# A graph-attention kernel: destination query rows one to a partition on 128 partitions, and two PSUM banks for the keys

### What does this kernel compute?

```python
h = jnp.maximum(_layernorm(x, axis=-1), 0.0)
q = (h @ Wq.T + bq).reshape(N, 8, 16)
k = (edge_attr @ Wk.T + bk).reshape(-1, 8, 16)
v = (h @ Wv.T + bv).reshape(N, 8, 16)
qs, qd = (q[src], q[dst])
in_m = jnp.sum(qs * k, axis=-1)
out_m = jnp.sum(qd * k, axis=-1)
diag_m = jnp.sum(qs * qd, axis=-1)
att = jnp.power(distance, lam)
score = (_segment_softmax(in_m * SCALE, dst, N) + _segment_softmax(out_m * SCALE, dst, N)
         + _segment_softmax(diag_m * SCALE, dst, N)) * att
o = jax.ops.segment_sum(score[..., None] * v[dst], dst, num_segments=N)
out = x + leaky_relu(o.reshape(N, 128) @ Wo.T + bo, 0.1)
```

### What does the change do?

Each window of 128 q rows is loaded with one row (512 bytes) to a partition on all 128 partitions; the bytes are the same. One matmul with 128 rows picks a tile's rows, in place of two accumulated ones with 64 rows. The mask keys have one copy per edge in place of two, are broadcast to 128 partitions by one transfer of 512 KB in place of two of 256 KB to 64 partitions each, and are compared with the partition's number. `qd_ps` takes one bank, and `k_ps` two, so that the keys of a group may be computed while those of the group before are still being read. Two small places at the end of the edge pass that follow the new shapes are cut from the diff.

```diff
@@ -40,9 +40,6 @@
 GRP = 4
 NG = SUP // GRP
 QUAD = 4
-SLOT = 2
-WIDE = GRP // SLOT
-KP = P // SLOT
 RING = 2 * NG
 A = 3
 CH = A * H
...
@@ -68,7 +65,7 @@
 def gnn_kernel(nc, x, idx, dst_rows, dst_prev, dst_first, tile_first, ea, dist, wqvT, bqv, wkT, bk, woT, bo, lam,
                ident_in, iota_in, ramp_in, node_in, heads_in, out):
     q_tab = nc.dram_tensor("q_tab", (NPAD + P, F), F32, kind="Internal").ap()
-    near_tab = nc.dram_tensor("near_tab", (NSUP * SLOT, NCH, WIDE * NG, SLOT, P), BF16, kind="Internal").ap()
+    near_tab = nc.dram_tensor("near_tab", (NSUP, NCH, SUP, P), BF16, kind="Internal").ap()
     v_tab = nc.dram_tensor("v_tab", (NPAD, F), F32, kind="Internal").ap()
     pa_tab = nc.dram_tensor("pa_tab", (P, NCH, (A + 1) * W1), F32, kind="Internal").ap()
     state = nc.dram_tensor("state", (EPAD, ROW), F32, kind="Internal").ap()
...
@@ -160,7 +157,7 @@
         bqv_sb = sb("bqv_sb", [P, 2 * F])
         zeros = sb("zeros", [P, F])
         rel = sb("rel", [P, T])
-        near = sb("near", [P, NCH, SLOT, P], BF16)
+        near = sb("near", [P, NCH, P], BF16)
         nfirst = sb("nfirst", [P, 4])
         at_i = sb("at_i", [P, 2], I32)
         at_f = sb("at_f", [P, 3])
...
@@ -258,17 +255,16 @@
                 store(k, k % 2)
             sp.wait_ge(zeros_ready, 1)
             sp.dma_start(q_tab[NPAD:NPAD + P, :], zeros[:, :]).then_inc(zeros_out, 16)
-            sp.wait_ge(near_ready, SLOT)
-            for a in range(NSUP * SLOT):
-                sp.dma_start(near_tab.rearrange("a c m s i -> a m c (s i)")[a],
-                             near[a * WIDE * NG:(a + 1) * WIDE * NG, :, :, :].rearrange("p c s i -> p c (s i)")
+            sp.wait_ge(near_ready, 1)
+            for a in range(NSUP):
+                sp.dma_start(near_tab.rearrange("a c m i -> a m c i")[a], near[a * SUP:(a + 1) * SUP, :, :]
                              ).then_inc(near_out, 16)
             sp.wait_ge(pa_ready, 3)
             for a in range(A - 1):
                 sp.dma_start(pa_tab[:, :, a * W1:(a + 1) * W1], pa[:, :, 0, :]).then_inc(pa_out, 16)
             sp.dma_start(pa_tab[:, :, (A - 1) * W1:], pa[:, :, :, :].rearrange("p c k i -> p c (k i)")
                          ).then_inc(pa_out, 16)
-            sp.wait_ge(near_out, 16 * NSUP * SLOT)
+            sp.wait_ge(near_out, 16 * NSUP)
             sp.wait_ge(pa_out, 16 * A)
             sp.wait_ge(zeros_out, 16)
             for b in range(2):
...
@@ -381,8 +377,7 @@
                                     dst_f[:, ::P].unsqueeze(2).to_broadcast([P, NCH, P]), ALU.subtract
                                     ).then_inc(pool_step, 1)
             pool.wait_ge(pool_step, 2)
-            for j in range(SLOT):
-                nc.gpsimd.tensor_scalar(near[:, :, j, :], by_chunk(rel[:, :]), float(j), None, ALU.subtract).then_inc(near_ready, 1)
+            nc.gpsimd.tensor_copy(near[:, :, :], by_chunk(rel[:, :])).then_inc(near_ready, 1)
             batch(0)
             batch(1)
             for m in range(2, NB):
...
@@ -556,10 +551,10 @@
 
         ea_sb = sb("ea_sb", [P, QUAD, SUP * P])
         idx_sb = sb("idx_sb", [P, QUAD, SUP], I32)
-        near_sb = sb("near_sb", [P, QUAD, WIDE * NG, SLOT * P], BF16)
+        near_sb = sb("near_sb", [P, QUAD, SUP, P], BF16)
         picked = sb("picked", [P, 2])
         pa_sb = sb("pa_sb", [P, QUAD, A + 1, W1])
-        window = sb("window", [P, RING, WIDE, SLOT, F])
+        window = sb("window", [P, RING, GRP, F])
         onehot = sb("onehot", [P, 2, GRP * P])
         qsrc = sb("qsrc", [P, RING, GRP, F])
         kq = sb("kq", [P, 2, 2, GRP * P])
...
@@ -592,8 +587,8 @@
         cfac = sb("cfac", [P, 2, CH])
         part = sb("part", [P, 2, 2, CH])
         fixed = sb("fixed", [P, 3, CH])
-        k_ps = psum("k_ps", [P, GRP * P])
-        qd_ps = psum("qd_ps", [P, SLOT, 2 * WIDE, P])
+        k_ps = psum("k_ps", [P, 2, GRP * P])
+        qd_ps = psum("qd_ps", [P, GRP * P])
         qs_ps = psum("qs_ps", [P, 2, GRP * P])
         max_ps = psum("max_ps", [P, A, W1])
         lg_ps = psum("lg_ps", [P, 4 * P])
...
@@ -665,10 +660,6 @@
 
             return (NG * q + m) % RING, (NG * q + m) // RING
 
-        def by_half(tile):
-
-            return tile.rearrange("p (h w i) -> p h w i", h=SLOT, w=WIDE)
-
         def scanned(h, q):
 
             return None if isinstance(h, int) and QUAD * h + q < 1 else QUAD * h + q - 1
...
@@ -681,11 +672,9 @@
                 sp.dma_start(idx_sb[:, q, :], idx[bass.ds(u, 1), :, :].rearrange("a p n -> (a p) n")
                              ).then_inc(idx_in[q], 16)
                 need(sp, onehot_ready, NG * (u - QUAD + 1))
-                for half in range(SLOT):
-                    sp.dma_start(near_sb[half * KP:(half + 1) * KP, q, :, :].rearrange("p m i -> p (m i)"),
-                                 near_tab[bass.ds(u % NSUP * SLOT + half, 1), bass.ds(u // NSUP, 1), :, :, :].rearrange(
-                                     "a c m s i -> (a c) (m s i)").to_broadcast([KP, WIDE * NG * SLOT * P])
-                                 ).then_inc(near_in[q], 16)
+                sp.dma_start(near_sb[:, q, :, :].rearrange("p m i -> p (m i)"),
+                             near_tab[bass.ds(u % NSUP, 1), bass.ds(u // NSUP, 1), :, :].rearrange(
+                                 "a c m i -> (a c) (m i)").to_broadcast([P, SUP * P])).then_inc(near_in[q], 16)
                 need(sp, k_ready, NG * (u - QUAD + 1))
                 sp.dma_start(ea_sb[:, q, :], ea[bass.ds(u, 1), :, :].rearrange("a p n -> (a p) n")
                              ).then_inc(ea_in[q], 16)
...
@@ -696,10 +685,7 @@
                         min_val=0, max_val=N, skip_runtime_bounds_check_because="dst is a node's number")
                     need(sp, qd_ready, NG * u + g - RING + 1)
                     for j in range(GRP):
-                        half, w = j // WIDE, j % WIDE
-                        sp.dma_start(window[half * KP:(half + 1) * KP, r, w, :, :],
-                                     q_tab[bass.ds(base[j], P), :].rearrange("(p s) f -> p s f", s=SLOT)
-                                     ).then_inc(window_in[r], 16)
+                        sp.dma_start(window[:, r, j, :], q_tab[bass.ds(base[j], P), :]).then_inc(window_in[r], 16)
 
                 need(sp, weighted_ready, u - QUAD + 1)
                 sp.dma_start(pa_sb[:, q, :, :].rearrange("p k i -> p (k i)"),
...
@@ -763,8 +749,8 @@
                 p, g = (q + m // NG) % QUAD, m % NG
                 if g == 0:
                     pe.wait_ge(ea_in[p], 16 * (h + (q + m // NG) // QUAD + 1))
-                need(pe, kd_ready, n)
-                nc.tensor.matmul(k_ps[:, :], wk_sb[:, :], ea_sb[:, p, g * GRP * P:(g + 1) * GRP * P],
+                need(pe, kd_ready, n - 1)
+                nc.tensor.matmul(k_ps[:, m % 2, :], wk_sb[:, :], ea_sb[:, p, g * GRP * P:(g + 1) * GRP * P],
                                  start=True, stop=True).then_inc(k_ready, 1)
 
             def pick(h, q, m):
...
@@ -773,12 +759,9 @@
                 pe.wait_ge(window_in[r], 16 * GRP * (2 * h + w + 1))
                 need(pe, qd_copied, n)
                 pe.wait_ge(onehot_ready, n + 1)
-                for w_, s in itertools.product(range(WIDE), range(SLOT)):
-                    for half in range(SLOT):
-                        k = slice(half * KP, (half + 1) * KP)
-                        at = (w_ * SLOT + s) * P
-                        t = nc.tensor.matmul(qd_ps[:, half, w_, :], window[k, r, w_, s, :],
-                                             onehot[k, m % 2, at:at + P], start=s == 0, stop=s == SLOT - 1)
+                for j in range(GRP):
+                    at = slice(j * P, (j + 1) * P)
+                    t = nc.tensor.matmul(qd_ps[:, at], window[:, r, j, :], onehot[:, m % 2, at], start=True, stop=True)
                 t.then_inc(qd_ready, 1)
 
             def turn(h, q, m):
...
@@ -843,13 +826,13 @@
                 n = NG * (QUAD * h + q) + m
                 act.wait_ge(k_ready, n + 1)
                 need(act, prods_ready, n - 1)
-                nc.scalar.activation(kq[:, m % 2, 0, :], k_ps[:, :], ACT.Identity, bias=bk_col[:, 0:1]
+                nc.scalar.activation(kq[:, m % 2, 0, :], k_ps[:, m % 2, :], ACT.Identity, bias=bk_col[:, 0:1]
                                      ).then_inc(k_copied, 1)
 
             def take_qd(h, q, m):
                 n = NG * (QUAD * h + q) + m
                 act.wait_ge(qd_ready, n + 1)
-                nc.scalar.copy(by_half(kq[:, m % 2, 1, :]), qd_ps[:, :, 0:WIDE, :]).then_inc(qd_copied, 1)
+                nc.scalar.copy(kq[:, m % 2, 1, :], qd_ps[:, :]).then_inc(qd_copied, 1)
 
             def take_logits(v):
                 act.wait_ge(heads_summed, NG * (v + 1))
...
@@ -936,10 +919,10 @@
                 n = NG * (QUAD * h + q) + m
                 p, g = (q + m // NG) % QUAD, m % NG
                 if g == 0:
-                    dve.wait_ge(near_in[p], 16 * SLOT * (h + (q + m // NG) // QUAD + 1))
```

(19 more changed lines are left out.)

### Where does the old version spend its time?

The page is one execution under the profiler, slowest core; times in us unless marked ns, Lnnn a source line. Parts: engine busy times, 40 slices in busy tenths (PEclk is TensorE's granted clock), DMA queues, the critical chain, the costliest instruction groups (busy, mean ns, idle before and its releaser), DMA issues. The chain is left out here.

```text
span 2518.4 us, 49521 instructions
## 1 busy us (share of the span) xinstructions
PE 1886.7 (75%) x14038; PEld 1081.3 (43%) x14038; DVE 1739.6 (69%) x2901; ACT 921.6 (37%) x1915; POOL 1822.5 (72%) x1874
## 2 busy tenths in 40 slices
PE   4617788888888787888787888878788878885244
PEld 3504444444444444444444444444444444443233
DVE  7745766677767777777676777667677777776355
ACT  3412333444334433444343343434344434343000
POOL 6767777777777777777777777777777777773563
PEclk8758999899889998999898898999899989998555
DMA  5568887788878887888787978788788887882344
GB/s 180 199 166 230 249 221 219 219 228 229 220 216 220 243 226 218 229 226 229 208 228 214 245 218 221 216 221 227 212 232 220 240 228 221 222 222 80 93 134 139
DMA packets 290944, 529.35 MB, mean 210 GB/s; under 512 B 82297, under 2 KB 196601, under 8 KB 277482
## 3 DMA queue, kind: packets, MB, share of 16 engines
q1 hardware_dynamic: 214186, 340.89, 48.6%
q0 software_dynamic: 59616, 119.35, 20.4%
q10 hardware_dynamic: 16992, 67.77, 6.9%
HBM read 442.73 MB, written 85.00 MB: 210 GB/s over the span
## 5 line engine op out<-in xcount | busy, mean ns | idle before, releaser
L728 POOL DMA_INDIRECT qsrc<-q_tab,idx_sb x1664 | 1603.2, 963 | 517.8 <-issue 497.1
L951 DVE SCALAR_TENSOR_TENSOR prod<-k_ps,bk_col,kq 128x512 f32<-128x512 f32 x416 | 309.8, 745 | 589.1 <-PE lg_ps L757 554.0
L852 ACT COPY kq<-qd_ps 128x512 f32<-128x512 f32 x416 | 243.6, 586 | 964.1 <-PE qd_ps L780 893.2
L767 PE MATMUL k_ps<-ea_sb,wk_sb 128*128 128x512 f32 x832 | 513.1, 701 | 79.0 <-DMA ea_sb<-in_ea 59.6
L780 PE MATMUL qd_ps<-onehot,window 64*128 64x128 f32 x6656 | 540.1, 307 | 0.0
L790 PE MATMUL qs_ps<-ident,qsrc 128*128 128x128 f32 x1664 | 290.4, 301 | 319.0 <-DMA qsrc<-q_tab,idx_sb 300.9
L955 DVE TENSOR_TENSOR prod<-qs_ps,kq 128x1024 f32<-128x1024 f32 x416 | 505.2, 1214 | 0.0
L780 PEld LDWEIGHTS qd_ps<-onehot,window 64*128 64x128 f32 x6656 | 454.2, 208 | 79.5 <-issue 76.7
L790 PEld LDWEIGHTS qs_ps<-ident,qsrc 128*128 128x128 f32 x1664 | 188.3, 149 | 590.3 <-issue 487.3
L846 ACT ACTIVATE kq<-k_ps,bk_col 128x512 f32<-128x512 f32 x416 | 285.9, 687 | 303.8 <-PE k_ps L767 293.7
L757 PE MATMUL lg_ps<-prod,heads 128*32 128x384 f32 x3328 | 361.8, 507 | 1.5 <-DVE prod L955 1.5
(11 more groups left out here) (148 smaller groups left out, 1080.6 us busy)
## 6 DMA issues: line engine op xcount, KB each, us to landing
ea_sb<-in_ea SPq DMA_DIRECT2D x104, 1024.0 KB
window<-q_tab SPq DMA_DIRECT2D x1664, 64.0 KB
state<-rows ACTq DMA_DIRECT2D x104, 576.0 KB
near_sb<-near_tab SPq DMA_DIRECT2D x208, 256.0 KB
pa_sb<-pa_tab SPq DMA_DIRECT2D x104, 258.0 KB
qsrc<-q_tab,idx_sb POOLq DMA_INDIRECT x1664
xs<-in_x SPq DMA_DIRECT2D x28, 448.0 KB, 4.6
q_tab<-qs SPq DMA_DIRECT2D x14, 448.0 KB, 2.7
```

Source lines behind the costliest of these rows:

```text
L728: pool.indirect_dma_start(out=qsrc[:, r, j, :], out_offset=None, in_=q_tab, in_offset=bass.IndirectOffsetOnAxis(ap=idx_sb[:, q, g * GRP + ...
L767: nc.tensor.matmul(k_ps[:, :], wk_sb[:, :], ea_sb[:, p, g * GRP * P:(g + 1) * GRP * P], start=True, stop=True).then_inc(k_ready, 1)
L852: nc.scalar.copy(by_half(kq[:, m % 2, 1, :]), qd_ps[:, :, 0:WIDE, :]).then_inc(qd_copied, 1)
L951: nc.vector.scalar_tensor_tensor(out=prod[:, g % 2, 2, :], in0=k_ps[:, :], scalar=bk_col[:, 0:1], in1=kq[:, g % 2, 1, :], op0=ALU.add, op1 ...
```

### What were the times without the change?

| what | before |
|---|---|
| median of 3 runs | 2523.53 us |
| the profiled execution's own time | 2520.17 us |
| its span in the profile | 2518.4 us |
| granted TensorE clock, mean | 0.872 |
| PE busy | 1886.7 us (75%) |
| VectorE busy | 1739.6 us (69%) |
| ScalarE busy | 921.6 us (37%) |
| GpSimd busy | 1822.5 us (72%) |
| DMA packets, bytes | 290944, 529.35 MB |

### What was expected?

The prediction took GpSimd's issue of 1,664 indirect DMAs (2121 us) to bound the edge pass, with the DMA nearly full. No gain plus a 60 us stall, 2523 + 60, gave about 2583 us, stated as 2580 us, range 2512 to 2690 us.

### Faster or slower?

The edit hardly moved the run time (-0.15%).

The change makes next to no difference: over 34 runs each the median is 2517.91 us after and 2520.84 us before, a ratio of 0.9985 with a 95% interval of 0.9979 to 0.9991. That is 0.15% less, outside the noise but too little to matter. The profiled execution after took 2512.17 us (span 2510.3 us); the two profiled executions lie further apart (8 us) than the medians (2.9 us).

A forecast was written before the change was run, and what follows sets the result against it.

The forecast's parts named there:

- GpSimd sets the pace: Edge pass: GpSimd's 1,664 indirect DMAs, 1603.2 us busy plus 517.8 us before them, together 2121 us, hardly ever wait.
- shorter TensorE work earns nothing: Edge pass: shorter picks (540.1 us busy before) and a second bank of the keys shorten non-limiting work, so no credit.
- the price of the added packets: Edge-pass window loads: 106,496 added packets at 43 ns each, 4.6 ms of one engine or 287 us of all 16.
- a straight line through the mean packets of two DMA queues: Line through q1 and q10 packets, giving an estimated 43 ns a packet plus 0.030 ns a byte.
- a DMA share of 0.96 as the point where things land late: Edge pass: added packets lift the DMA share from 0.82 to about 0.96, so windows and source rows land late.
- The forecast stall of 60 us: Edge pass: TensorE waits for late loads and GpSimd begins to wait too, about 3% of the pass, 60 us.

### Why the prediction missed

It forecast 2580 us, slower with a chance of 0.60, and gave a time within 0.3% a chance of 0.28; the kernel stayed where it was, to 0.15%.

**The main cause of the outcome.** GpSimd issues the 1,664 gathers of source rows one after the other, 0.94 us each and 0.30 us between, in both kernels alike. That took 2121 us before (1603.2 busy and 517.8 idle, nearly all of it plain issue) and 2109 us after, nearly all of the edge pass. It is shown and not only argued: with one gather in four left out, 520 us of issue, the kernel after fell by 480 us to 2038.3 us; with half of the windows left out instead it took 2512.5 us, no different from the 2517.9 us of the full kernel, whose runs spread from 2512.3 to 2524.3 us. That also sets the DMA aside: the left-out gathers were 27 MB, the left-out windows 55 MB. The change touches no gather, so the time stayed: 2520.8 to 2517.9 us.

**Right: GpSimd sets the pace, and shorter TensorE work earns nothing.** TensorE's busy time fell from 656 to 616 us of 800 and came back as waiting: its wait for gathered rows rose from 300.9 to 480.7 us. Its granted clock, 1 at the level of 2.4 GHz and 0.5 at 1.2 GHz, fell too, from 0.92 to 0.87 on average. In the kernel before the picks of a group took 2.08 us after a wait of 5 us, and 1.16 us with TensorE busy just before; after the change these were 1.91 and 1.06 us. So more waiting also gave part of the saved work back. The second bank removed 19 us of waits of the key matmul for VectorE, and putting the keys back in one bank left 2518.2 us.

**Wrong: the price of the added packets.** The step was a straight line through the mean packets of two DMA queues, SyncE's loads and ScalarE's stores (91 ns at 1,592 bytes, 164 ns at 3,988 bytes), whose intercept of 43 ns was taken for the fixed cost of a packet; it priced a packet of 512 bytes at 59 ns, one of 1,024 bytes at 74 ns, and the change at +4.6 ms of engine time. Leaving out half of the windows gave 30 ns for a packet of 512 bytes. The packet of 1,024 bytes follows as an estimate: with the keys in half transfers, as before the change, SyncE's queue q1 took 19,130 us, of which 212,992 x 29.8 ns = 6,347 us were windows; before the change it took 19,583 us, so its 106,496 packets took 19,583 - (19,130 - 6,347) = 6,800 us, 64 ns each. The packet records of the traces say the same directly: a mean of 30.2 ns at 512 bytes after, and of 65.4 ns at 1,024 bytes before. The packets of these two sizes took 6.45 ms together after and 6.98 ms before, so the doubling of the packets cost no engine time at all (-0.5 ms in place of +4.6 ms).

The fixed cost itself was sized wrong. Within q1 of the kernel after, the median packet took 9 ns at 4 bytes, 27 ns at 512, 85 ns at 2,064 and 309 ns at 8,192: nearly a straight line that starts at about 9 ns and not at 43. By that estimate the 106,496 added packets would have cost 9 ns each, 1.0 ms. Even this did not appear, as the packets of 1,024 bytes had taken longer than the line gives them (median 60 ns before the change, and 47 ns in the same kernel with one gather in four left out); why, no run here separates. These times hold for these kernels, as what else is in flight changes them: the packets of 8,192 bytes, a mean of 328 ns in the kernel after, took 387 ns when only the keys came in half transfers again.

The Trainium skill, page "DMA: Bandwidth & Descriptors", section "Specifications", puts the smallest transfer for line rate at 512 bytes. By that rule the new packets are just large enough to lose nothing, and the 30 ns against 64 ns agree.

**Missed: what the broadcast of the keys saves.** The prediction did not count the merging of two half transfers into one. Put back alone, the two halves raised the time of q1 from 43.9% to 47.6% of 16 engines, 1.5 of the 1.95 ms that the change saved there: 0.46 ms in the packets of the keys and 0.79 ms in those of the edge attributes that SyncE issues next. From before the change to after it, the packets of the edge attributes took 0.85 ms less, those of the windows 0.5 ms and those of the keys 0.41 ms. None of it changed the time of the kernel (2513.6 us in one run with the halves back).

The Trainium skill, page "DMA: Bandwidth & Descriptors", section "Rules for kernel authors", advises one transfer to 128 partitions over two to disjoint halves, because both halves use the same 16 DMA engines. That measurement agrees in direction; why a half transfer's packets and those of the load behind it take longer, no run here separates.

**Wrong: a DMA share of 0.96 as the point where things land late.** After the change the share was 0.76 and not 0.96. TensorE waited 0.6 us for windows; it waited longer for gathered rows only because its own work had become shorter under GpSimd's unchanged pace, and GpSimd itself waited 8.2 us for TensorE (9.4 before). The forecast stall of 60 us, and with it the 2580 us, rested on this step, and the size of 3% had no row behind it. The level fails elsewhere too: a variant of the kernel before with three of four gathers, and with one load in place of two for each pair of windows, ran at a share of 1.06, moved 264 GB/s (the kernel before moved 226) and kept TensorE busy for 95% of the time, with 11.5 us of waits for gathered rows. The share sums packet times that overlap, so its distance from 1 is no measure of what is left. Still, that variant felt its load: one of SyncE's issues there had a median of 3.69 us in place of 0.58.

**Not in the prediction at all: the next limit was SyncE.** GpSimd takes 20 us for a unit (16 gathers of 1.25 us), and before the change SyncE needed 17 to 19 us to issue a unit's loads. With one gather in four left out, the kernel before stopped at 2333.2 us: GpSimd waited 226.5 us for indices that SyncE had yet to load. Halving the number of its window issues at the same bytes brought it to 2094.6 us. The layout after took 2038.3 us with one gather in four left out. So the change is worth 295 us under that cut, and the full number of gathers hides it. Which part of the 295 us is the shorter window issue (469 to 333 ns), which the one broadcast and which TensorE's own work was not run apart.

**Open:** the 2.9 us that the medians differ by. In the profiled executions GpSimd's gathers were busy for 11.9 us less, as fewer of them took longer than the usual 0.94 us (86 over 0.96 us in place of 109, up to 1.6 us). What lengthens those few is not shown, nor whether they make the 2.9 us.

### What carries over to other kernels?

When one engine issues a fixed number of instructions back to back through a whole stage, price a change there by what it does to that engine, and look for the next limit by thinning that engine's work, not by reading busy shares: two kernels with the same time were 295 us apart once the pace was lifted. Don't take a packet's fixed cost from the mean packets of different queues, and don't read the DMA share as a fraction of what is possible; compare packets of different sizes within one queue, or the engine time before and after leaving out one known transfer. An engine that issues many small DMAs has a budget of its own: with the gathers thinned in the kernel before, 16 window issues took 14 of the 19 us that SyncE needed for a unit.

### What did the runs show of the hardware that was not expected?

- The DMA share of the profile can exceed 1: 1.06 over 1,400 us at 264 GB/s. How long a packet takes depends on what else is in flight, and not on the rate alone: the same packets of 8,192 bytes had a mean of 328 ns in the kernel after (226 GB/s), 336 ns in it with one gather in four left out (274 GB/s), 395 ns in the kernel before with that cut (229 GB/s), and 503 ns at the share of 1.06 (264 GB/s).
- The median packet of q1 in the kernel after took 9 ns at 4 bytes, 27 ns at 512, 140 ns at 3,584 and 309 ns at 8,192.
- SyncE's issue of a 64 KB load took 469 ns when it went to 64 partitions as 1,024 bytes each, and 333 ns when it went to 128 partitions as 512 bytes each; more packets did not lengthen the issue.
- With a broadcast of 512 KB to 128 partitions as two transfers of 64 partitions, the queue took 1.5 ms more of DMA engine time over 104 units than with one, 14 us of one engine for each; more of it fell on the load issued next (0.79 ms) than on the broadcast itself (0.46 ms).
